# Edge attention loop of a four-layer graph network: instructions over four steps instead of one, and another order on VectorE

### What is the reference?

```python
dk = silu(edge_attr @ Wdk.T + bdk)
dv = silu(edge_attr @ Wdv.T + bdv)
attn = sum(q[dst] * k[src] * dk, axis=1)
attn = silu(attn) * cosine_cutoff(edge_weight)
msg = v[src] * dv * attn[:, None]
agg = segment_sum(msg, dst, num_segments=N)
```

### What was edited?

The q-k product is one VectorE instruction per half, over four steps, and waits for all four gathers; the factor `q_scale` moves from it into ScalarE's silu of the scores. That silu is one instruction per half too. The scatter's one-hot holds plain ones, made by one ScalarE instruction per half, and the cutoff is multiplied into the attention weight by a new small VectorE instruction. VectorE's order in a turn becomes: product, pick, four scores, four adds, weight, four messages.

```diff
                 def pick_q(i, n, windows):
-                    pe.wait_ge(paired, i * U + n * G + G)
+                    pe.wait_ge(paired, i * 2 + n + 1)
...
                 def weigh(i, n):                     # ScalarE
-                    for k in halves(n):
-                        act.wait_ge(scored, i * U + k + 1)
-                        nc.scalar.activation(attn[:, k:k + 1], score[:, k:k + 1], ACT.Silu).then_inc(weighted, 1)
+                    half = slice(n * G, n * G + G)
+                    act.wait_ge(weighted, i * 2 + n)
+                    act.sem_inc(tick, 1)
+                    act.wait_ge(scored, i * U + n * G + G)
+                    nc.scalar.activation(attn[:, half], score[:, half], ACT.Silu,
+                                         scale=keep["q_scale"][:, 1:2]).then_inc(attended, 1)
...
                 def mark(i, n):
-                    nc.scalar.activation(spot_now[:, n * G:n * G + G, :], spots[:, bass.ds(i * U + n * G, G), :],
+                    nc.scalar.activation(spot_now[:, half], spots[:, bass.ds(i * U + n * G, G), 0],
                                          ACT.Copy).then_inc(spotted, 1)
...
-                    for k in halves(n):
-                        act.wait_ge(distanced, i * U + k + 1)
-                        nc.scalar.activation(hot[:, k, :], apart[:, k, :], ACT.Relu, bias=spot_now[:, k, 1:2],
-                                             scale=spot_now[:, k, 2:3]).then_inc(hots, 1)
+                    act.wait_ge(distanced, i * U + n * G + G)
+                    nc.scalar.activation(hot[:, half, :], apart[:, half, :], ACT.Relu, bias=1.0,
+                                         scale=-1.0).then_inc(hots, 1)
...
-                def pair(i, n, k):
-                    dve.wait_ge(gathered[k], i * 16 + 16)
-                    nc.vector.scalar_tensor_tensor(prod[:, k, :], ps_q[:, k % G // 2, k % 2, :],
-                                                   keep["q_scale"][:, 1:2], kv[:, k, 0:D], ALU.mult,
-                                                   ALU.mult).then_inc(paired, 1)
+                def pair(i, n):
+                    half = slice(n * G, n * G + G)
+                    for k in halves(n):
+                        dve.wait_ge(gathered[k], i * 16 + 16)
+                    nc.vector.tensor_tensor(prod[:, half, :], ps_q[:, :, :, :].rearrange("p a b f -> p (a b) f"),
+                                            kv[:, half, 0:D], ALU.mult).then_inc(paired, 1)
...
                 def weigh(i, n):                     # VectorE
+                    half = slice(n * G, n * G + G)
+                    dve.wait_ge(attended, i * 2 + n + 1)
+                    nc.vector.tensor_tensor(weight[:, half], attn[:, half], spots[:, bass.ds(i * U + n * G, G), 1],
+                                            ALU.mult).then_inc(weighted, 1)
+                    dve.wait_ge(weighted, i * 2 + n + 1)
                     for k in halves(n):
-                        dve.wait_ge(weighted, i * U + k + 1)
-                        nc.vector.scalar_tensor_tensor(message[:, k, :], kv[:, k, D:2 * D], attn[:, k:k + 1],
+                        nc.vector.scalar_tensor_tensor(message[:, k, :], kv[:, k, D:2 * D], weight[:, k:k + 1],
                                                        d_kv[:, k, D:2 * D], ALU.mult, ALU.mult).then_inc(messaged, 1)
...
                     dve.wait_ge(q_picked, next_i * U + b + G + U)
-                    for k in range(3):
-                        pair(next_i, 1 - n, b + k)
-                    add(i, a, windows)
-                    pair(next_i, 1 - n, b + 3)
-                    add(i, a + 1, windows)
+                    pair(next_i, 1 - n)
                     if ahead:
                         pick_places(i + 1, n)
-                    score_step(next_i, b)
-                    add(i, a + 2, windows)
-                    score_step(next_i, b + 1)
-                    add(i, a + 3, windows)
-                    score_step(next_i, b + 2)
-                    score_step(next_i, b + 3)
+                    for k in range(b, b + G):
+                        score_step(next_i, 1 - n, k)
+                    for k in range(a, a + G):
+                        add(i, k, windows)
                     weigh(next_i, 1 - n)
```

More of the change, by code:

```diff
@@ L1279, in attention_edges @@
             src_now = sc.sb("src_now", [P, U], I32)
-            spot_now = sc.sb("spot_now", [P, U, 3])
+            spot_now = sc.sb("spot_now", [P, U])
             apart = sc.sb("apart", [P, U, P], F16)
@@ L1287, in attention_edges @@
             attn = sc.sb("attn", [P, U])
+            weight = sc.sb("weight", [P, U])
             ps_d = sc.ps("ps_d", [P, G, 512])
@@ L1292, in attention_edges @@
             (consts, set_up, sources, spotted, distanced, hots, multiplied, q_picked, picks, activated, paired, scored,
-             weighted, messaged, scattered, added, stored, tick) = (sc.sem(n) for n in (
+             attended, weighted, messaged, scattered, added, stored, tick) = (sc.sem(n) for n in (
                  "consts", "set_up", "sources", "spotted", "distanced", "hots", "multiplied", "q_picked", "picks",
-                 "activated", "paired", "scored", "weighted", "messaged", "scattered", "added", "stored", "tick"))
+                 "activated", "paired", "scored", "attended", "weighted", "messaged", "scattered", "added", "stored", "tick"))
             block = sc.block()
@@ L1398, in scatter @@
                 def scatter(i, n):
-                    pe.wait_ge(hots, i * U + n * G + G)
+                    pe.wait_ge(hots, i * 2 + n + 1)
                     pe.sem_inc(tick, 1)
@@ L1435, in weigh @@
                 def weigh(i, n):
-                    for k in halves(n):
-                        act.wait_ge(scored, i * U + k + 1)
-                        nc.scalar.activation(attn[:, k:k + 1], score[:, k:k + 1], ACT.Silu).then_inc(weighted, 1)
+                    half = slice(n * G, n * G + G)
[4 more added lines that the diff above has]
+                                         scale=keep["q_scale"][:, 1:2]).then_inc(attended, 1)
                 def mark(i, n):
-                    act.wait_ge(hots, i * U + n * G)
+                    half = slice(n * G, n * G + G)
+                    act.wait_ge(hots, i * 2 + n)
                     act.sem_inc(tick, 1)
@@ L1453, in mark @@
                         nc.scalar.activation(apart[:, k, :], keep["iota"][:, 0:P], ACT.Abs,
-                                             bias=spot_now[:, k, 0:1], scale=-1.0).then_inc(distanced, 1)
-                    for k in halves(n):
-                        act.wait_ge(distanced, i * U + k + 1)
-                        nc.scalar.activation(hot[:, k, :], apart[:, k, :], ACT.Relu, bias=spot_now[:, k, 1:2],
-                                             scale=spot_now[:, k, 2:3]).then_inc(hots, 1)
+                                             bias=spot_now[:, k:k + 1], scale=-1.0).then_inc(distanced, 1)
+                    act.wait_ge(distanced, i * U + n * G + G)
+                    nc.scalar.activation(hot[:, half, :], apart[:, half, :], ACT.Relu, bias=1.0,
+                                         scale=-1.0).then_inc(hots, 1)
                 act.sem_inc(activated, G)
@@ L1485, in pick_places, with score_step @@
                                             ALU.is_equal).then_inc(picks, 1)
-                def pair(i, n, k):
-                    dve.wait_ge(gathered[k], i * 16 + 16)
-                    nc.vector.scalar_tensor_tensor(prod[:, k, :], ps_q[:, k % G // 2, k % 2, :],
-                                                   keep["q_scale"][:, 1:2], kv[:, k, 0:D], ALU.mult,
-                                                   ALU.mult).then_inc(paired, 1)
-                def score_step(i, k):
-                    dve.wait_ge(paired, i * U + k + 1 + G)
+                def pair(i, n):
[4 more added lines that the diff above has]
+                                            kv[:, half, 0:D], ALU.mult).then_inc(paired, 1)
+                def score_step(i, n, k):
+                    dve.wait_ge(paired, i * 2 + n + 2)
                     dve.wait_ge(activated, i * U + k + 1 + G)
@@ L1542, in _ @@
                 dve.sem_inc(added, G)
-                dve.sem_inc(paired, G)
+                dve.sem_inc(paired, 1)
                 dve.wait_ge(set_up, 1)
@@ L1547, in _ @@
                 dve.wait_ge(q_picked, G + U)
+                pair(0, 0)
                 for k in range(G):
-                    pair(0, 0, k)
-                for k in range(G):
-                    score_step(0, k)
+                    score_step(0, 0, k)
                 weigh(0, 0)
```

### Where does the old version spend its time?

How to read it: one execution, slowest core, us unless ns; L and a number is a source line. 1 busy time by engine, 2 the same in 40 slices (tenths; PEclk the granted TensorE clock), 3 DMA queues, 4 the chain that set the end, 5 groups by cost and what they waited for, 6 DMA issues and landing times. The chain is left out here.

```text
span 2778.8 us, 48002 instructions
## 1 busy us (share of the span) xinstructions
PE 2083.3 (75%) x8393; PEld 1116.7 (40%) x8394; DVE 1754.7 (63%) x5919; ACT 1260.4 (45%) x3448; POOL 618.8 (22%) x632
## 2 busy tenths in 40 slices
PE   2187566666597698499894849889989999865994
PEld 1022211111254455355452425445555555533553
DVE  5998888888700601600376738888888888856105
ACT  0297988888300100100131027777877777741100
POOL 3600000000000000100000125655655556531001
PEclk7599555555698899799997969999999999987997
DMA  0000100000155402410322316666666666656715
GB/s 15 0 0 4 47 0 0 0 0 0 47 174 184 138 24 67 137 35 19 123 77 76 115 57 170 176 181 173 179 180 178 178 171 181 179 177 208 223 61 153
DMA packets 227753, 285.32 MB, mean 103 GB/s; under 512 B 23840, under 2 KB 192104, under 8 KB 227705
## 3 DMA queue, kind: packets, MB, share of 16 engines
q1 hardware_dynamic: 186441, 146.65, 17.5%
q0 software_dynamic: 41280, 138.31, 16.9%
HBM read 224.75 MB, written 60.12 MB: 103 GB/s over the span
## 5 line engine op out<-in xcount | busy, mean ns | idle before, releaser
L1382 PE MATMUL edge_ps_d<-edge_w,edge_attr 65*128 65x512 f32 x880 | 446.4, 631 | 79.7 <-DMA edge_attr<-attr_t 77.4
L1361 POOL DMA_INDIRECT edge_kv<-kv,edge_src_now x440 | 460.4, 1046 | 201.9 <-issue 105.5
L683 PE MATMUL agg_sums<-first_adj,agg_parts 128*128 x2400 | 417.2, 337 | 71.7 <-DVE agg_parts L637 71.7
L536 PE MATMUL build_part<-build_col_hot,build_row_hot 128*128 128x200 f16 x816 | 273.5, 349 | 172.1 <-DVE build_col_hot L476 83.1
L683 PEld LDWEIGHTS agg_sums<-first_adj,agg_parts 128*128 128x128 f16 x2400 | 235.1, 99 | 254.8 <-issue 89.3
L510 DVE TENSOR_TENSOR first_adj<-first_adj,build_part 128x200 f32 x816 | 289.6, 355 | 3.8 <-PE build_part L536 2.7
L1490 DVE SCALAR_TENSOR_TENSOR edge_prod<-edge_ps_q,all_q_scale,edge_kv 128x256 f32<-128x256 f32 x440 | 203.3, 480 | 94.0 <-DMA edge_kv<-kv,edge_src_now 88.3
L1382 PEld LDWEIGHTS edge_ps_d<-edge_w,edge_attr 65*128 65x128 f32 x880 | 158.6, 199 | 230.9 <-issue 227.5
L262 ACT ACTIVATE build_distance<-all_iota,build_row_now 128x128 f16<-128x128 f16 x816 | 249.3, 388 | 3.3
L1433 ACT ACTIVATE edge_d_kv<-edge_ps_d 128x512 f32<-128x512 f32 x440 | 233.2, 600 | 37.4 <-PE edge_ps_d L1382 36.8
L536 PEld LDWEIGHTS build_part<-build_col_hot,build_row_hot 128*128 128x128 f16 x816 | 85.5, 105 | 360.1 <-DVE build_col_hot L476 347.1
(11 more groups left out here) (246 smaller groups left out, 2540.2 us busy)
## 6 DMA issues: line engine op xcount, KB each, us to landing
adj_copy<-first_adj SPq DMA_DIRECT2D x8, 2500.0 KB
second_adj<-adj_copy SPq DMA_DIRECT2D x6, 2500.0 KB
edge_attr<-attr_t SPq DMA_DIRECT2D x440, 32.5 KB
edge_dst_all<-dst_place SPq DMA_DIRECT2D x110, 128.0 KB, 3.9
agg_t<-agg_staged SPq DMA_DIRECT2D x64, 200.0 KB, 1.9
agg_raw<-x SPq DMA_DIRECT2D x75, 128.0 KB, 2.1
gcn_agg<-agg_t SPq DMA_DIRECT2D x75, 128.0 KB, 2.7
edge_kv<-kv,edge_src_now POOLq DMA_INDIRECT x440, 4.5
```

Of the source, the lines that this page charges most:

```text
L536: nc.tensor.matmul(part[:, k % GROUP, 0:NODE_TILES * BUILD_W], rows.hot[:, k, :], col_hot[:, k % GROUP, :], start=True, stop=True).then_in ...
L683: last = nc.tensor.matmul(ps[:, par, h, 0:CHUNK], parts[:, s, part, h * P:(h + 1) * P], adj[:, s, bass.ds((j * 2 + par) * CHUNK, CHUNK)], ...
L1361: nc.gpsimd.indirect_dma_start(kv[:, k, :], None, io["kv"], bass.IndirectOffsetOnAxis(ap=src_now[:, k:k + 1], axis=0), bounds_check=NODES_ ...
L1382: nc.tensor.matmul(ps_d[:, k % G, :], attr[:, k, :], w[:, :], start=True, stop=True).then_inc(multiplied, 1)
```

### What were the times without the change?

| | |
|---|---|
| time, median of 3 runs | 2783.05 us (2780.47 to 2791.37) |
| span of the profiled execution | 2778.8 us |
| busy in the span: TensorE / VectorE / ScalarE / GpSimd | 75% / 63% / 45% / 22% |
| busy from 1800 to 2100 us: TensorE / VectorE / ScalarE / GpSimd | 269.98 / 261.05 / 236.36 / 179.17 us of 300 |
| granted TensorE clock in that stretch | 0.97 |
| first and last q-k product on VectorE | 1658.4 and 2469.3 us |

### Faster or slower?

Run time went up by 3.1%.

The changed kernel takes 2870.24 us (2869.2 to 2872.73, four runs) against 2783.41 us for the kernel before: ratio 1.0311, 95% interval 1.0295 to 1.0327, so 87 us slower. The spans of the two profiled executions differ by 92.3 us (2871.1 and 2778.8). The stretch from the first to the last q-k product went from 810.9 to 897.8 us (1662.6 to 2560.4), 86.9 us longer, so nearly all of the loss lies in the edge loop. The rest of the 92.3 us is 4.2 us ahead of it and 1.2 us behind.

The account below looks back on a forecast made before the run. The prediction took the edge loop to be bound by the gather loop over two halves; added terms of 1.55 us per two halves, 0.78 per half, made 85 us in all. It predicted 2866 us, between 2815 and 2910; slower 0.79.

Parts of the forecast that it names:

- The loop is closed by the gather, not by VectorE's busy time: Edge loop: 9.9 us from message to product plus VectorE's 4.8 us make 14.7 us, twice the half's 7.37.
- The wide product: Edge loop, behind the last landing: one product waiting for all four gathers adds 0.75 us per two half rounds.
- The adds: Between product and messages: 0.41 us for a fourth add, by estimate 0.3 us for adds waiting for each other.
- The weight multiply: VectorE, behind the last landing: the small new multiply adds 0.1 us per two half rounds.
- The rival: Gathers land before the product, so VectorE's saved 0.6 us per half shows: about 2715 us; faster given 0.13.

### Why was the prediction right?

The forecast was 2866 us, 83 us slower; measured were 2870.24 us, 87 us slower, ratio 1.0311 (1.0295 to 1.0327). The loop that the forecast named is the one that sets the time, and its terms have the right sign. That the size came out so close is in part luck: two errors worked against each other.

**The main cause.** The edge loop is paced by the reuse of a half's gather buffers: messages done, gathers issued and landed (their data is in), product, scores, next messages, over two half rounds of four steps each. VectorE's part of this loop runs from the start of a half's last product, which waits for the last gather, to the end of its messages; the gathers' part runs from there to the next such product. The change lengthened VectorE's part by 2.00 us, 1.00 per half round: 0.74 for the wide product, which waits for all four gathers, 1.05 for the block of four adds and 0.19 for the weight multiply. Means over the loops from 1750 to 2450 us of each trace, in us:

| kernel | VectorE's part | gathers' part | half round |
|---|---|---|---|
| before | 4.73 | 10.05 | 7.39 |
| changed | 6.73 | 9.77 | 8.25 |
| changed, each gather waits for its own message alone | 6.74 | 8.79 | 7.77 |
| changed, product split into four again | 5.97 | 9.42 | 7.70 |
| before, with the new order of VectorE alone | 5.78 | 9.46 | 7.62 |

The third kernel shows that the loop sets the pace: VectorE's program is as changed, the gathers' part alone is shorter, by 0.98 us, and the half round by half of that. Of the 87 us, 41 came back, which VectorE's busy time cannot explain.

**"The loop is closed by the gather, not by VectorE's busy time": held.** The forecast argued that 9.9 and 4.8 us add up to twice the half round. That is no evidence, since the two parts reach from one product of a half to its next and so always make two half rounds. What does show it, beside the kernel just named: VectorE's busy time per half round fell from 6.36 to 6.22 us (604.2 us for 95 half rounds before, 528.5 for 85 after, from 1750 to 2450 us), while its waits for the gathers doubled, from 76.6 us (750 us of trace) to 154.5 (840 us), some 102 half rounds each.

**The wide product, +0.75 us per loop by forecast: held.** It takes 1.225 us, forecast was 1.2; from its start to the next instruction 1.14 us pass, where a product before held VectorE 0.40, so 0.74. The trace has 1.05 ns per element between 417 ns for 256 elements, in the kernel with the product split into four, and 1225 ns for 1024. The Trainium skill, page "VectorE: DVE Perf Modes", section "Specifications", gives VectorE 0.96 GHz, and its section "Walkthrough: the 8-slice pipeline in each mode" gives one result per cycle in the mode that takes fp32, by estimate 1.04 ns per element; the trace agrees. With the product split into four again the ratio falls from 1.0311 to 1.0143, about 47 us, where the term gave 41.

**The adds, +0.71 us per loop by forecast: too small.** It was made up of 0.41 us for a fourth add and 0.3 us for adds that wait for each other, which came from no row. With the new order alone, in the kernel before, VectorE's part is 1.05 us longer: four adds in a row hold VectorE 2.06 us, where three between other instructions held it about 1.0, since an add that waits for the one before starts 0.56 us after it and not 0.33. This kernel loses 25 us only (ratio 1.0090, 1.0067 to 1.0113), because the gathers' part is 0.59 us shorter: the last gather lands 4.0 us after its start and not 4.4, and VectorE no longer waits for TensorE's scatter. Why the gathers land sooner in that order is not shown.

**The weight multiply, +0.1 us: 0.19 in the trace; the silu over four scores was left out.** The 0.1 came from no row either. With the old order and four products in the changed kernel the silu and the multiply stand bare and cost 35 us (1.0125, 1.0093 to 1.0157), with a wait of 0.49 us per half for ScalarE. In the changed kernel the adds cover the silu: from the new order alone (1.0090) to the changed kernel with four products (1.0143) it is 0.5 points, some 15 us, and VectorE's part grows by 0.19 us, the weight multiply's own. So the 87 us split into about 25 for the order, 15 for the silu, weight and one-hots together, and 47 for the wide product; each of these differences carries an uncertainty of some 10 us.

**Where the errors worked against each other.** The terms made 1.55 us per loop, where VectorE's part grew by 2.00: some 25 us too little over 109 half rounds. On the other side the forecast left the gathers' part as it was, and it became 0.28 us shorter, some 15 us. In the kernel before, VectorE waited 21.5 us (14 times) for TensorE's scatter in front of an add; the forecast quotes this wait and has no term for its end. In 17 of 93 loops from 1750 to 2450 us there, the product came more than 5.0 us after the start of its last gather, together 22.5 us later than by the median of 4.44; after the change it never did, and the median is 4.39. The forecast's terms make 85 us and so 2868; it stands 2 us below its own sum.

**The rival, gathers that land early enough for the saved work to show (2715 us): did not come.** The median from issue to landing is 4.4 us after the change, 4.5 before. Its price was too high as well: it took VectorE's saving as 0.6 us per half round, and VectorE's busy time fell by 0.14. The Trainium skill, page "DMA: Bandwidth & Descriptors", section "Anatomy of one DMA — SWDGE (gpsimd) path", fits a transfer from GpSimd with about 2.0 us plus bytes over 436 GB/s, which would be an estimate of 2.6 us for a gather of 256 KB. The time measured here is longer, 4.4 to 4.5 us, with a GpSimd instruction of 1.03 us in it, and the measured time counts.

**What stays open.** The adds could not be moved out of the loop without closing another: ahead of the product they waited for TensorE's scatter (2958.39 us), behind the messages TensorE waited for them, in part at a granted clock of 0.55 (2856.25 us). So the adds' cost in the full changed kernel is known only through the order alone. The one-hots were not tried by themselves.

### What carries over to other kernels?

When an engine waits for a transfer into a buffer that it has itself to set free, the time of a round is the loop from freeing to freeing again over the number of rounds that it spans; list what stands behind the last landing, not what the engine does in all. That the parts of such a loop add up to the round proves nothing; shorten one part by an edit and see whether the round follows. Merging several instructions into one can save busy time but makes the first wait for the last input, and puts work that ran while the transfers came in behind the last landing; here that was 47 of the 87 us. An interleaved order that looks untidy may be filling such waits: before tidying it, mark for each instruction whether it runs before or after the last input lands.

### What did the runs show of the hardware that was not expected?

A VectorE add that waits for the semaphore of the add before it starts 0.56 us after it (median), while between other VectorE instructions the next starts 0.33 us after an add of the same shape, though one add lasts 0.41 us in both cases. VectorE's instructions overlap: in the kernel before, 440 products of 480 ns filled 203.3 us. The gathers' time to landing goes with the order of the other work by a few tenths: medians of 4.5 us in the kernel before, 4.2 with the new order alone, 4.1 with four products in the new order, 4.7 with the adds ahead of the product. TensorE's granted clock was lower in the two kernels in which the adds and the scatter held each other up: 0.85 with the adds ahead of the product and 0.91 with them behind the messages, against 0.99 in the changed kernel, all from 1750 to 2450 us. With the adds behind the messages, eight scatter products took 3.48 us after an idle time of 2.08 us (granted clock 0.55), against 1.97 after 0.56 (1.00).
